# Ten rounds of scores in place of fourteen in a graph layer on one core

### Which function is being tuned?

```python
x_t = x @ W2.T
er = (x * att_r).sum(-1)[dst]
f_srt = concatenate([x[src], edge_attr]) @ W1.T
e = leaky_relu(er + (f_srt * att_l).sum(-1), 0.01)
e_max = segment_max(e, dst)
ex = exp(e - e_max[dst])
alpha = ex / segment_sum(ex, dst)[dst]
h = segment_sum(x_t[src] * alpha[:, None], dst)
out = layernorm(x + layernorm(h + bias) * gamma + beta)   # one row per node
```

### What does the change do?

The first three quarters have five rounds in place of nine: of 32, 66, 98, 64 and 34 blocks. The five rounds of the last quarter stay. Chunks have at most 18 blocks as before, but a round can have up to six. For the rounds of the first three quarters behind the very first one, and for the first round of the last quarter, VectorE makes the products one chunk at a time behind the groups ahead of the round, a chunk every second group.

```diff
-    ROUNDS = [(k, b0, b1, lo) for k in range(KB - 1) for b0, b1, lo in ((0, 32, 0), (32, 64, 32), (64, 98, 64))]
+    ROUNDS = [(0, 0, 32, 0), (0, 32, 98, 0), (1, 0, 98, 0), (2, 0, 64, 0), (2, 64, 98, 64)]
     ROUNDS += [(KB - 1, b0, b1, lo) for b0, b1, lo in ((0, 32, 0), (32, 64, 32), (64, 82, 64), (82, 92, 64),
                                                        (92, 98, 64))]
...
-        cuts = [b0, b1] if b1 - b0 <= 18 else [b0, (b0 + b1) // 2, b1]
+        m = -(-(b1 - b0) // 18)
+        cuts = [b0 + (b1 - b0) * i // m for i in range(m + 1)]
...
+    SCORES_AT = {}
+    for n, rs in ROUNDS_AT.items():
+        cs = CHUNKS_OF[rs[0]]
+        if n and CHUNKS[cs[0]][0] < (KB - 1) * EP + 32:
+            for i, c in enumerate(cs):
+                SCORES_AT[max(0, n - 2 * (len(cs) - i))] = c + 1
...
                 if not rounds and 0 <= n - 3 < NG:
                     norms(n - 3)
+                if n in SCORES_AT and SCORES_AT[n] > next_c[0]:
+                    source_scores(SCORES_AT[n] - next_c[0])
```

### What does the profiler show before the change?

How to read it: one execution, slowest core, us unless ns; L and a number is a source line. 1 busy time by engine, 2 the same in 40 slices (tenths; PEclk the granted TensorE clock), 3 DMA queues, 4 the chain that set the end, 5 groups by cost and what they waited for, 6 DMA issues and landing times.

```text
span 951.3 us, 9766 instructions
## 1 busy us (share of the span) xinstructions
PE 367.3 (39%) x2268; PEld 341.7 (36%) x2268; DVE 767.9 (81%) x1661; ACT 531.4 (56%) x2017; POOL 652.9 (69%) x626
## 2 busy tenths in 40 slices
PE   1799799301666666667862654000000000000000
PEld 1788699300565666566862643000000000000000
DVE  7986999594788879888884765425999999999996
ACT  1322242000466666766861674104579899998997
POOL 4767887777777777777777710367778777877730
PEclk9996555555778778877975886555555555555555
DMA  5879449521522322332321321027666767886653
GB/s 206 308 237 312 141 130 310 154 72 40 182 64 66 69 63 68 74 66 60 85 63 42 69 41 28 12 73 269 206 212 206 272 238 264 282 286 237 221 196 146
DMA packets 89858, 144.35 MB, mean 152 GB/s; under 512 B 64348, under 2 KB 65423, under 8 KB 85858
## 3 DMA queue, kind: packets, MB, share of 16 engines
q1 hardware_dynamic: 62244, 86.75, 27.2%
q0 software_dynamic: 23088, 41.91, 16.1%
q10 hardware_dynamic: 4468, 15.07, 4.7%
HBM read 100.85 MB, written 46.03 MB: 154 GB/s over the span
## 4 chain that ended last, share of the span: by engine, by line
POOL 37%; DVE 23%; issue 14%; PE 11%; ACT 8%; DMA 5%; SPq 0%; DVEq 0%; POOLq 0%; ACTq 0%
POOL xs L651 21%; POOL xs L697 15%; PE psA L996 5%; PE psG L1007 3%; DVE prod L1207 3%; ACT yard L838 3%; DVE elb L1210 3%; ACT xs L884 2%; DVE yard L1343 2%; DVE yard L1357 2%; DMA xs<-in_x_dram 2%; ACT yard L825 2%; DVE prod L1461 1%; DMA xs<-rank_pairs,smi 1%; POOL prod L651 1%
## 5 line engine op out<-in xcount | busy, mean ns | idle before, releaser
L697 POOL DMA_INDIRECT xs<-in_x_dram,srcb x392 | 400.4, 1021 | 128.8 <-issue 127.6
L651 POOL DMA_INDIRECT xs<-slot_rows,qidx x196 | 226.3, 1155 | 64.5 <-issue 59.4
L884 ACT ACTIVATE xs<-xs,arx 128x64 f32<-128x64 f32 (+1 forms) x748 | 250.3, 426 | 10.9 <-DVE arx L1469 10.9
L996 PE MATMUL psA<-yard,xs 128*65 128x128 f32 x784 | 119.9, 313 | 28.4 <-DVE yard L1343 22.4
L996 PEld LDWEIGHTS psA<-yard,xs 128*65 128x65 f32 x784 | 105.1, 162 | 33.3 <-DVE yard L1343 24.3
L1007 PE MATMUL psG<-w,yard 65*128 65x129 f32 x784 | 106.5, 288 | 2.1 <-DVE yard L1357 2.1
L1343 DVE TENSOR_SCALAR yard<-iota,lrb,wb 128x128 f32<-128x128 f32 x392 | 106.0, 359 | 0.7 <-PE psA L996 0.2
L1007 PEld LDWEIGHTS psG<-w,yard 65*128 65x128 f32 x784 | 101.6, 206 | 2.3 <-DVE yard L1357 2.3
L825 ACT COPY yard<-psA 65x384 f32<-65x384 f32 x132 | 60.9, 461 | 69.7 <-PE psA L996 52.4
L928 PEld LDWEIGHTS psG<-att,xs 128*128 128x128 f32 x416 | 92.1, 325 | 15.0 <-ACT xs L748 15.0
L928 PE MATMUL psG<-att,xs 128*128 128x2 f32 x416 | 87.7, 333 | 12.5 <-ACT xs L748 12.5
(11 more groups left out here) (247 smaller groups left out, 633.9 us busy)
## 6 DMA issues: line engine op xcount, KB each, us to landing
home<-in_x_dram SPq DMA_DIRECT2D x13, 1664.0 KB, 12.0
out_dram<-xs SPq DMA_DIRECT2D x13, 1664.0 KB, 7.0
slot_rows<-yard SPq DMA_DIRECT2D x64, 192.0 KB, 2.3
xs<-in_x_dram ACTq DMA_DIRECT2D x23, 512.0 KB, 3.7
yard<-in_x_dram SPq DMA_DIRECT2D x14, 832.0 KB, 7.6
xs<-in_x_dram,srcb POOLq DMA_INDIRECT x392, 2.6
xs<-slot_rows,qidx POOLq DMA_INDIRECT x196, 3.2
attr_rows<-in_edge_attr_dram SPq DMA_DIRECT2D x1, 3125.0 KB, 19.6
```

The source lines that it names most:

```text
L651: gp.indirect_dma_start(to, None, table, bass.IndirectOffsetOnAxis(ap=numbers, axis=0)).then_inc(s, 16)
L697: gp.indirect_dma_start(xs[:, g % RING, 0:D], None, x[:, :], bass.IndirectOffsetOnAxis(ap=srcb[:, g:g + 1], axis=0)).then_inc(s_gs[c % GS] ...
L884: ins = A.activation(wt[i % WR][0:np_, j, :], wt[i % WR][0:np_, j, :], ACT.Identity, bias=fin[i % FN][0:np_, 2, j:j + 1], scale=fin[i % FN ...
L996: ins = T.matmul(psA[0:E1, u % 2, j * BK:(j + 1) * BK], xs[:, (k * EP + b0 + j) % RING, :], hotw[u % 4][:, j, :], start=True, stop=True)
```

### How fast was the old version?

| | |
|---|---|
| median of 3 runs | 954.43 us (952.59 to 954.58) |
| profiled execution, own time | 953.26 us |
| its span | 951.3 us |
| VectorE (DVE) busy | 767.9 us, 81% |
| GpSimd (POOL) busy | 652.9 us, 69% |
| ScalarE (ACT) busy | 531.4 us, 56% |
| TensorE (PE) busy | 367.3 us, 39% |
| chain that ended last | POOL 37%, DVE 23%, issue 14%, PE 11%, ACT 8%, DMA 5% |

### What did the forecast say?

GpSimd's in-order gathers were taken to bound the stage, not VectorE. About 10 us saved on VectorE come out ahead of a wait for a gather, and longer rounds cost nothing: sum 0, so 954.0 us, between 951.5 and 956.5.

### Did it help?

About level: a run takes 0.38% more time than it did.

| | before | after |
|---|---|---|
| median of 20 runs each | 954.83 us (951.53 to 959.04) | 957.86 us (955.09 to 961.35) |
| profiled execution, own time | 953.26 us | 958.49 us |
| its span | 951.3 us | 956.5 us |
| VectorE (DVE) busy | 767.9 us | 758.5 us |
| GpSimd (POOL) busy | 652.9 us | 656.4 us |

The ratio is 1.0038, 95% interval 1.0027 to 1.0048: the change makes the kernel slower by 3.6 us (2.6 to 4.6). VectorE was relieved as planned: it is 9.4 us less busy. The end came later all the same.

The account below looks back on a forecast made before the run.

Parts of the forecast that it names:

- the limit of the stage: Stage the change touches: GpSimd issues 392 gathers in order, 0.945 us each, gaps near 0.3 us; VectorE, though busiest, doesn't set the end.
- Four rounds fewer: First three quarters: four rounds removed at about 2.4 us each, about 10 us of VectorE time, with no gather issued earlier.
- some 12 us to spare: Late in the stage: VectorE at 495 us, still some 12 us ahead of the gather it waits for.
- Its way there: VectorE from block 325's gather at 471 us, through one chunk (2.6 us), half a group and 17.5 us, to 495 us.
- the earlier gather that it starts from: Block 325, last chunk of the last quarter's first round, 66 before the last gather: expected near 471 us.
- half a group: Part of VectorE's way from block 325's gather to 495 us, put at about 3.5 us.
- the round behind it: The stretch between 477.68 and 495.21 us in the kernel before, taken over as 17.5 us of VectorE's way.
- the later gather: Gather for the second chunk of the last quarter's round of blocks 32 to 64; VectorE idled 12.38 us until 510.13.
- The strongest way to slower: Waits for blocks 259 and 325 inside groups, and products ahead of PE's work, eat 12 us and 4 more: 958 us; slower 0.13.
- that slack: The 12 us by which VectorE was to be ahead of the gather it waits for late in the stage.
- the gathers' own pace: Late gathers go out at 1.25 us each, 32 in 40 us, the last at 550.9 us; GpSimd isn't waiting for VectorE.

### Why was the prediction wrong?

The forecast was "no change", 954.0 us within 951.5 to 956.5; the kernel took 957.86 us against 954.83 us before, by the ratio 3.6 us more.

What held: the limit of the stage is GpSimd's stream of gathers, not VectorE, though VectorE is the busiest engine. The start of the last gather and the end of the kernel moved together: what follows takes 400.4 us before and 400.2 us after, and 399.4 to 400.9 us in the four other kernels that were run. Four rounds fewer were to take about 10 us off VectorE (its busy time fell by 9.4 us over the whole kernel), and that bought nothing. VectorE was to reach the gather that it waits for late in the stage with some 12 us to spare, and it waited 13.48 us for it. Its way there was 3.5 us longer than the sum had it (498.66 in place of 495 us): the earlier gather that it starts from came at 474.2 and not at 471 us, and half a group, put at 3.5 us, took 1.7 us, while the round behind it took 20.2 us in place of 17.5. With the later gather some 4.6 us late as well, nothing hung on that. The strongest way to slower, longer rounds whose waits for later blocks eat that slack, put the time at 958 us. That it lies close to the measured time is luck, for the slack was not eaten, and in the run in which those waits remained (24.5 us in sum) but the score vector and the bias row were read from PSUM, the longer rounds cost nothing that the runs resolve.

What failed is one step: that the gathers' own pace, 1.25 us each, stays what it was whatever VectorE does, because GpSimd waits for no semaphore of VectorE. It waits for VectorE without one. A gather that starts while VectorE adds or multiplies two operands from SBUF gets longer by what is left of that instruction, less 0.12 us. Behind 237 us the gathers took 9.8 us beyond 0.94 us each before and 14.9 us after, of which 6.9 and 12.2 us fell under these two instructions; the 392 gathers took 400.4 us before and 406.4 after, and the gather that VectorE waits for came 4.6 us later (514.7 against 510.1 us), the last one 5.3 us later (556.3 against 550.9).

The main cause is shown by taking it away: with the score vector and the bias row read from PSUM, everything else as it was, the old rounds took 946.58 us and the new ones 946.52 us. The 3 us between them vanish, and both are 7 us faster than the kernel before on the same chip (953.62 us). The six runs of each spread over 4 us, so a rest of about two microseconds either way can't be excluded by the times. In the profiles, the stretch from the 148th gather to the last, which took 313.5 us before and 318.6 us after, took 306.9 and 306.4 us.

Of the two halves of the change, the long rounds alone took 958.89 us and the spreading of the products alone 954.86 us, beside 953.62 us. The traces suggest why. With fewer rounds VectorE repeats the same 2.82 us cycle for longer, and two gathers, one of them held, take 2.82 us too, so that the hold recurs in each cycle; a round in between shifts the two against each other. Removing work from VectorE would so have taken away what used to break the pattern. No run varied the length of these stretches by itself, and the pattern is only part of the loss: in the changed kernel the loss under the products, which are no part of the cycle, grew by as much (2.7 us, 1.24 us of it with a single gather) as that under the bias addition.

The trace of before had the hint: the shortest gather and the median took 0.940 and 0.945 us, and yet the mean was 1.021 us. The prediction took the median for the pace and put no question to the difference, some 30 us over 392 gathers. About a third of it lay behind 237 us, where the change works; in the part ahead, the loss hardly moved (22.1 us before, 23.0 after).

The Trainium skill has the rule: the page "SBUF — State Buffer", section "SBUF: two separate sides", says that VectorE and GpSimd share one pair of SBUF ports that is locked for a whole instruction, among others by a VectorE instruction with two SBUF inputs against a GpSimd operation that reads SBUF. The trace agrees for the gather, which reads its indices (`srcb`) from SBUF: 1.23 us in place of 0.94. That page of the Trainium skill has the lock work the other way as well, with the one that starts first holding the ports for its whole instruction. The trace doesn't agree with that: the bias additions of the changed kernel that start under a gather are as long as the others (0.56 us).

### What carries over to other kernels?

When a stream of GpSimd gathers sets the end, ask of VectorE's instructions not only how long they are but what they read: one operand from PSUM in place of SBUF made the gathers of the kernel before 6.5 us shorter in sum and that kernel 7 us faster, at the same instruction count but for two copies. Compare the median with the mean of a repeated instruction that should be constant, and lay its long cases over the other engines' timelines. Work removed from an engine that isn't the limit can still move the limit, for it changes when the rest of its work falls.

### What did the runs show of the hardware?

A gather can be delayed with no semaphore involved, and the profile books it as busy time of the gather, not as a wait: the idle time before the gathers is 128.8 us before and 128.9 us after. The hold was sharp: none for gathers that start under a `TENSOR_TENSOR` with one operand in PSUM (0.003 us on average), and the full rest of the instruction, less 0.12 us, for two in SBUF (82 gathers behind 237 us in the two traces, all within 0.01 us). The order counts: the twelve gathers that started in the first 0.044 us of such an instruction were not held.

Gathers and VectorE fell into step by themselves: 1.23 and 0.98 us in turn, with two gaps of 0.3 us, against a VectorE cycle of 2.82 us, up to seven times in a row in the changed kernel and eleven with the long rounds alone.

The last stage holds more of it. There VectorE's residual addition over two SBUF tiles takes 3.63 us on average at its full width of 3328 columns, and the gathers of slots, whose median is 0.946 us, took up to 4.247 us in the changed kernel. The longest starts 0.20 us into such an addition, and its length is the rule again: 3.43 us of the addition are left, less 0.12 us and added to 0.94 us that makes 4.25 us. The 196 gathers of this stage took 39.6 us beyond 0.94 us each, and 38.6 us of that fell on the 17 that were under this addition 0.12 us after their start. No run took that addition's second operand out of SBUF, so what it would be worth to the kernel stays open:

```profile
L660 POOL DMA_INDIRECT xs<-slot_rows,qidx x196: 912/946/4247, 635.9 to 918.2; - x196
```

```profile
682.09 3.63 DVE L1466 TENSOR_TENSOR xs<-xs,home 128x3328 f32<-128x3328 f32 x1
682.29 4.25 POOL L660 DMA_INDIRECT xs<-slot_rows,qidx  x1 [0.30 <-issue]
```
